# ScalarE's order in an RK4 recurrence: the square of the state between the two full tanhs

### Which function is being tuned?

```python
B, T, N = 64, 128, 512        # here x is (16, 256, 512): 16 sequences, 256 steps
def _derivative(q, p, drive, coupling, bias):
    i_couple = jnp.tanh(q) @ coupling.T
    dq = q - q ** 3 / 3.0 - p + drive + i_couple + bias
    dp = EPSILON * (q + ALPHA - BETA * p)
    return (dq, dp)
def _rk4_step(q, p, drive, coupling, bias):
    dq1, dp1 = _derivative(q, p, drive, coupling, bias)
    dq2, dp2 = _derivative(q + 0.5 * DT * dq1, p + 0.5 * DT * dp1, drive, coupling, bias)
    dq3, dp3 = _derivative(q + 0.5 * DT * dq2, p + 0.5 * DT * dp2, drive, coupling, bias)
    dq4, dp4 = _derivative(q + DT * dq3, p + DT * dp3, drive, coupling, bias)
    q_next = clip(q + DT / 6.0 * (dq1 + 2 * dq2 + 2 * dq3 + dq4))
    p_next = clip(p + DT / 6.0 * (dp1 + 2 * dp2 + 2 * dp3 + dp4))
out = x + q_trace             # scan of _rk4_step over the 256 steps, drive = x[:, t]
```

### What does the change do?

ScalarE's program alone is changed. In each stage the square moves from behind the second full tanh to the place ahead of it, behind the wait for the second half of the state. VectorE's, TensorE's and GpSimd's programs are as they were.

```diff
-            def tanhs(n, k):
-                for h in range(2):
-                    act.wait_ge(rough_ready[h], n + 1)
-                    act.activation(t_hi(n, h), half(rough, h), ACT.Tanh, scale=one_over_s).then_inc(th_ready[h], 1)
-                for h in range(2):
-                    act.wait_ge(q_ready[h], n + 1)
-                    act.activation(half(tf_ps, h), half(q_raw, h) if k == 0 else half(q_ps, h), ACT.Tanh,
-                                   scale=one_over_s).then_inc(tf_ready[h], 1)
-
-            def square(dst, src):
-                act.activation(dst, src, ACT.Square, scale=one_over_s).then_inc(sq_ready, 1)
+            def rough_tanh(n, h):
+                act.wait_ge(rough_ready[h], n + 1)
+                act.activation(t_hi(n, h), half(rough, h), ACT.Tanh, scale=one_over_s).then_inc(th_ready[h], 1)
+
+            def full_tanh(n, k, h):
+                act.activation(half(tf_ps, h), half(q_raw, h) if k == 0 else half(q_ps, h), ACT.Tanh,
+                               scale=one_over_s).then_inc(tf_ready[h], 1)
+
+            def tanhs_and_square(n, k):
+                rough_tanh(n, 0)
+                rough_tanh(n, 1)
+                act.wait_ge(q_ready[0], n + 1)
+                full_tanh(n, k, 0)
+                act.wait_ge(q_ready[1], n + 1)
+                if k == 0:
+                    if n > 0:
+                        act.wait_ge(q3_v_ready, n // K)
+                    act.activation(q_ps, q_raw, ACT.Square, scale=one_over_s).then_inc(sq_ready, 1)
+                else:
+                    act.activation(sq, q_ps, ACT.Square, scale=one_over_s).then_inc(sq_ready, 1)
+                full_tanh(n, k, 1)
...
-                tanhs(n, 0)
-                if step > 0:
-                    act.wait_ge(q3_v_ready, step)
-                square(q_ps, q_raw)
+                tanhs_and_square(n, 0)
...
-                tanhs(n + 1, 1)
-                square(sq, q_ps)
+                tanhs_and_square(n + 1, 1)
```

More of the change, by code:

```diff
@@ L330, in _ @@
                     take_x(c + 1, 1)
-                tanhs(n + 2, 2)
-                square(sq, q_ps)
+                tanhs_and_square(n + 2, 2)
                 scaled(t["y_q"], q0_of(step), R_GAIN[1]).then_inc(y_q_ready, 1)
@@ L337, in _ @@
                     take_x(c + 1, 2)
-                tanhs(n + 3, 3)
-                square(sq, q_ps)
+                tanhs_and_square(n + 3, 3)
                 if step + 1 < T:
```

### Where does the old version spend its time?

The page is one execution under the profiler, slowest core; times in us unless marked ns, Lnnn a source line. Parts: engine busy times, 40 slices in busy tenths (PEclk is TensorE's granted clock), DMA queues, the critical chain, the costliest instruction groups (busy, mean ns, idle before and its releaser), DMA issues.

```text
span 1731.6 us, 96311 instructions
## 1 busy us (share of the span) xinstructions
PE 1162.8 (67%) x33045; PEld 1014.5 (59%) x33045; DVE 1421.2 (82%) x11429; ACT 1129.7 (65%) x7808; POOL 1121.5 (65%) x3586
## 2 busy tenths in 40 slices
PE   4666666666666666666666666666666666666665
PEld 3655655555555565655555555556555555655655
DVE  7888888888888888888888888888888888888887
ACT  3666666666666666666666666666666666666665
POOL 3666666666666666666666666666666666666665
DMA  1000000000000000000000000000000000000000
GB/s 45 4 16 15 16 16 4 16 16 16 15 5 15 16 16 16 16 3 16 15 16 16 4 16 16 16 16 16 4 16 16 16 16 4 16 15 16 10 9 9
DMA packets 9761, 24.01 MB, mean 14 GB/s; under 512 B 548, under 2 KB 552, under 8 KB 9272
## 3 DMA queue, kind: packets, MB, share of 16 engines
q1 hardware_dynamic: 9272, 17.86, 4.0%
HBM read 9.47 MB, written 8.39 MB: 10 GB/s over the span
## 4 chain that ended last, share of the span: by engine, by line
DVE 44%; ACT 30%; POOL 12%; issue 11%; PE 2%; DVEq 1%; DMA 0%; POOLq 0%
ACT t_hilo L296 14%; DVE t_hilo L458 12%; DVE pre L481 7%; DVE rough L490 7%; DVE tf_ps L473 7%; POOL r L401 5%; ACT q_v L291 4%; ACT tf_ps L299 4%; POOL e L358 4%; POOL r_new L358 4%; DVE base_up L464 3%; ACT q_m L291 3%; ACT b L291 2%; DVE t_lo_top L458 2%; ACT q_x L291 2%
## 5 line engine op out<-in xcount | busy, mean ns | idle before, releaser
L236 PE MATMUL g_ps<-t_hilo,w_lo 128*128 128x16 f16 x16384 | 590.7, 174 | 542.5 <-ACT t_hilo L296 520.2
L236 PEld LDWEIGHTS g_ps<-t_hilo,w_lo 128*128 128x128 f16 x16384 | 523.5, 104 | 670.5 <-ACT t_hilo L296 665.1
L296 ACT ACTIVATE t_hilo<-rough 128x32 f16<-128x32 f32 x2048 | 359.4, 222 | 395.5 <-DVE rough L490 391.0
L241 PE MATMUL g_ps<-t_hilo,w_hi 128*128 128x32 f16 x16384 | 610.6, 188 | 2.1 <-DVE t_lo_top L458 0.9
L241 PEld LDWEIGHTS g_ps<-t_hilo,w_hi 128*128 128x128 f16 x16384 | 518.7, 104 | 21.1 <-DVE t_lo_top L458 2.7
L458 DVE CUSTOM_DVE_ANT_1 t_hilo<-tf_ps,t_hilo 128x32 f16<-128x32 f32 x2048 | 308.7, 188 | 128.2 <-ACT tf_ps L299 99.1
L490 DVE SCALAR_TENSOR_TENSOR rough<-g_ps,pre 128x32 f32<-128x32 f32 x2048 | 304.1, 187 | 77.6 <-issue 4.3
L498 DVE SCALAR_TENSOR_TENSOR q_ps<-g_ps,rough 128x32 f32<-128x32 f32 x1536 | 235.1, 197 | 3.9 <-issue 3.5
L299 ACT ACTIVATE tf_ps<-q_ps 128x32 f32<-128x32 f32 x1536 | 205.6, 181 | 3.3 <-DVE q_ps L498 2.7
L481 DVE SCALAR_TENSOR_TENSOR pre<-tf_ps,base 128x64 f32<-128x64 f32 x768 | 172.0, 224 | 27.7 <-DVE tf_ps L473 1.5
L358 POOL TENSOR_TENSOR r_new<-rv,q_v 128x64 f32<-128x64 f32 x255 | 81.5, 320 | 169.5 <-ACT q_v L291 169.5
(11 more groups left out here) (73 smaller groups left out, 1870.3 us busy)
## 6 DMA issues: line engine op xcount, KB each, us to landing
x_nat<-in_x SPq DMA_DIRECT2D x32, 256.0 KB
out<-y_nat SPq DMA_DIRECT2D x32, 256.0 KB
c_nat<-in_L_cond_coupling SPq DMA_DIRECT2D x1, 1024.0 KB, 5.6
cond_nat<-in_cond SPq DMA_DIRECT2D x1, 32.0 KB, 5.2
bias_nat<-in_L_cond_bias SPq DMA_DIRECT2D x1, 2.0 KB
```

Source lines behind the costliest of these rows:

```text
L236: return pe.matmul(g_ps[j // HJ][:, j % HJ, 1, :], w_lo[:, k, j * P:(j + 1) * P], t_hilo[n % 2][:, k, 0, :], start=(j % HJ == 0 and k == 0 ...
L241: return pe.matmul(g_ps[j // HJ][:, j % HJ, :, :], w_hi[:, k, j * P:(j + 1) * P], t_hilo[n % 2][:, k, :, :], start=False, stop=(k == J - 1 ...
L296: act.activation(t_hi(n, h), half(rough, h), ACT.Tanh, scale=one_over_s).then_inc(th_ready[h], 1)
```

### How long did it take before?

| | |
|---|---|
| time, median of 3 | 1734.58 us (1734.18 to 1735.31) |
| profiled execution | 1733.69 us, its span 1731.6 us |
| VectorE busy | 1421.2 us (82%) |
| TensorE matmul / weight load busy | 1162.8 us (67%) / 1014.5 us (59%) |
| ScalarE busy | 1129.7 us (65%) |
| GpSimd busy | 1121.5 us (65%) |
| chain that ended last | DVE 44%, ACT 30%, POOL 12%, issue 11%, PE 2% |

### What did the forecast say?

VectorE was taken to set the pace behind the full tanhs in a serial loop of steps. Stage losses of 0, 0.03, 0.10 and 0.08 us sum to 0.21 us a step, 54 us, taken as 50: 1785 us, range 1762 to 1802.

### What happened to the run time?

Slower: a run takes 5.0% more time than it did.

The kernel became slower: 1820.54 us (1820.34 to 1820.76, four runs) against 1734.38 us for the kernel before. The ratio is 1.0498, with a 95% interval of 1.0479 to 1.0516. That is 86.2 us, or 86.2 / 256 = 0.337 us a step.

The account below looks back on a forecast made before the run.

Parts of the forecast that it names:

- VectorE sets the pace behind the tanhs and has next to no slack: Stage 2: the tanh pair ends at 905.84 and VectorE's second split starts at 905.88, leaving no slack.
- The earlier square buys nothing, since the cube stands behind the second split: VectorE's kept order: the cube comes after the second split, so having the square earlier gains nothing.
- In stage 1 the wait for TensorE hides most of the delay, 0.03 us of 0.10: Stage 1: rough starts about 0.07 us after pre alone would allow, waiting for TensorE; estimated cost 0.03 us.
- The square holds ScalarE for 0.10 us: ScalarE, stage 2: the instruction after the square starts 0.10 us later, so the second tanh ends about that much later.
- Stage 2 pays 0.10 us, stage 3 0.08 us: Stage 2: VectorE busy throughout, all 0.10 us lost; stage 3: tanh pair has some 0.03 us slack, 0.08 us lost.
- Stage 0 pays nothing, since VectorE waits there for GpSimd's chain and the delay hides behind it: Stage 0: VectorE waits for GpSimd's chain, so the later tanh costs 0.
- 54 us rounded down to 50 us, for slack not seen: Whole kernel: 0.21 us a step times 256 is 54 us, taken as 50 for TensorE's slack and ScalarE's overlap.
- The rival that the prediction named: Square holds the cube, second tanh follows closely, split keeps its time: about 1733 us; chance of within 0.2%: 0.03.

### Why the kernel got slower, and where the prediction missed

The kernel went from 1734.4 us to 1820.5 us. The main cause is a delay of the second full tanh on ScalarE. With the square ahead of it, that tanh starts 0.12 to 0.14 us later behind the first one and ends 0.13 to 0.15 us later. VectorE waits for it with the second split (what fp16 lost of the second half of the tanh), and everything that VectorE does up to the next rough state stands behind that split in its kept order: the cube, pre (cube and base added up) and rough (pre and TensorE's sums added up). VectorE had 0.02 to 0.04 us of slack there, so 0.11 to 0.12 us a stage are lost, in three of four stages: by the means of the steps 0.34 us a step, 87 us in 256 steps, against 86 us measured. The stretches from rough to rough show it (1.51, 1.59 and 1.49 us before; 1.62, 1.70 and 1.61 us after), and so does the change made in one stage alone: it cost 27.8 us, a third of the whole.

The prediction said 1785 us, and at most 1802 us. It went through these steps.

- *VectorE sets the pace behind the tanhs and has next to no slack.* Right. The second split started 0.32 to 0.33 us behind the first tanh before the change, and 0.44 us behind it after.
- *The earlier square buys nothing, since the cube stands behind the second split.* Right. The square was there at 951.46, and the cube started at 951.70, right behind the second split. The Trainium skill, "PSUM — Partial Sum Buffer", section "Engine vs sequencer instructions", says that ScalarE's, VectorE's and GpSimd's queues are strictly first in, first out. By that rule the cube cannot pass a split that waits; the trace agrees, with those 0.24 us.
- *In stage 1 the wait for TensorE hides most of the delay, 0.03 us of 0.10.* Wrong: this is the step that failed, and the largest miss of any stage. Rough started 0.33 us behind pre, while pre starts only 0.26 us behind the cube that it needs; the prediction took the other 0.07 us for a wait on TensorE's sums. With half of the large matmuls left out of the kernel before, TensorE had ended 0.11 us ahead of rough, and rough still started 0.33 us behind pre. With the new order in stage 1 alone the kernel took 0.108 us a step more, not 0.03. That is 0.08 us x 256 = 20 us of the miss. The trace before could have told it: in stage 0 TensorE's matmuls had ended 0.14 us ahead of rough (909.90 against 910.04), and pre and rough are as far apart. The chain that ended last shows what lies between them there (start us, us, what):

```profile
909.72 0.24 DVE pre L481
909.95 0.03 issue
909.98 0.02 DVEq L489
910.00 0.04 issue
910.04 0.20 DVE rough L490
```

In stage 1 pre has such a wait too, but it is for the base and stood at 904.49, while the wait for the cube is in pre itself: there the pair takes 0.26 us. In stage 0 the separate wait of pre is for base_up and comes last (at 909.65), and from base_up to pre it is 0.34 us (909.38 to 909.72). So the 0.07 us were VectorE's own.

- *The square holds ScalarE for 0.10 us.* Mis-sized: 0.14 us. The 0.10 was read between the square and a Copy that followed it. Between the square and a tanh it is 0.14 us. The function of the middle instruction does not matter (with a Tanh 0.14, a Copy 0.13, a Square 0.14 us), and the tanh's destination matters by 0.02 us (0.12 us when it writes to SBUF). What makes up the rest stays open.
- *Stage 2 pays 0.10 us, stage 3 0.08 us.* Right mechanism, low by 0.01 and 0.04 us a step, which is some 13 us. The hold was 0.04 us too small in both. In stage 2 a slack of 0.02 us on VectorE, which the prediction put at nothing, takes part of it back.
- *Stage 0 pays nothing, since VectorE waits there for GpSimd's chain and the delay hides behind it.* The number is right (the stretch has a mean of 1.93 us in both kernels), but the reason is not, so this term came out by luck. The second tanh is late there too, but VectorE clips the state ahead of its splits. Before the change the tanhs had ended 0.20 us ahead of the second split, and a split starts as little as 0.03 us behind its tanh elsewhere; the delay of 0.14 us ends in these 0.17 us, and the second split keeps its place (0.34 us behind the start of the clip in both). GpSimd's chain could hardly have hidden it: base_up, which needs that chain's last sum, started 0.13 us behind the cube, and two such instructions of VectorE that follow one another without a wait (base and v, at 906.41 and 906.54) are as far apart. Stage 0 was not run alone.
- *54 us rounded down to 50 us, for slack not seen.* The stages lost more than their 54 us and not less, so these 4 us were missing too.

The terms add up: 50 + 4 + 20 + 13 = 87 us against 86 us measured. By causes the two errors share stage 1. Of its 0.08 us, 0.07 are the wait for TensorE that was not there, 0.04 are the longer hold, and VectorE's slack of 0.03 us, which the prediction did not take off in stage 1, takes as much back. To mend either error alone already leads out of the range: without the wait for TensorE the prediction's sum would have been 0.28 us a step and about 1806 us, and with a hold of 0.14 us it would have been 0.33 us a step and about 1819 us. That second number is near the measured one by luck, as the wait that was not there and the slack that was left out nearly cancel.

The rival that the prediction named, a kernel as fast as before because the cube is held by the square, did not come about: with the square done 0.24 us ahead of it, the cube still started 0.12 us behind the second split, as it did before. The rival way for the delay, through TensorE, was tested on the kernel after: with half of the large matmuls left out it took 1818.7 us against 1820.5 us.

### What carries over to other kernels?

An instruction put ahead of another in an engine's queue is paid by whoever waits for the second one. So before moving a product forward, ask which of the two its reader needs first; where the reader's own order is kept, the earlier product is worth nothing. Before calling a gap ahead of an instruction a wait for another engine, look for the same pair where that engine has long been done: a gap that stays the same there is the pair's own cost, and not slack. In the chain that ended last, a wait that is an instruction of its own shows as a line of the engine's sequencer. Here profit from the early square would need the cube ahead of the second split; that was not tried, as the cube and the second tanh would read q_ps together. The Trainium skill, "PSUM — Partial Sum Buffer", section "PSUM bank collisions raise a hardware error", says that two engines must not touch one bank in the same partitions at once, reads included; no run here shows it.

### What did the runs show of the hardware that was not expected?

- What an ACTIVATE holds its successor for depends on which successor: behind the 128x64 square a Copy from SBUF to SBUF started 0.10 us later, a tanh into PSUM 0.13 to 0.14 us later, and a tanh into SBUF 0.12 us later. Copy and tanh differ in source and shape as well, and which of these counts was not isolated.
- The same tanh does not always take the same time: the second full tanh of 128x32 took 0.19 us in the kernel after, and 0.20 to 0.21 us (medians of the steps) in the one where a half square stood on either side of it. Where it started earlier it took longer, and its end stayed 0.38 us behind the first tanh's start.
- VectorE's instruction on the result of the one before starts 0.26 us behind that one's start (cube to pre), and 0.33 us behind it where the wait for that result is an instruction of its own (pre to rough; base_up to pre took 0.34 us in the step shown). Two that wait for nothing start 0.13 us apart.
- Busy time of overlapping instructions is no measure of work: the splits' busy sum rose from 308.7 to 371.1 us, while one of them took 188 and then 190 ns. TensorE's large matmuls did the same, from 610.6 to 682.0 us at 188 and then 189 ns each.
